# Attention energies with the keys spread over the heads instead of the queries, as 32-row by 64-query tiles in four PSUM banks, and a new order of the back stage

## The diff under test

- The keys are spread instead of the queries: `kd` holds, for each batch element, four copies of the keys (one for each head within a group of four), made by four VectorE operations in the stage of the first experts. The queries are no longer copied, and the buffer `qd` with its zeroing goes.
- A group of four heads lies in a strip of 32 rows. The energies of a group for one batch element are one product with K = 32 rows, 64 queries and 512 key columns. One energy task makes two units: two mask products, then four products on two strips and two halves of the output partitions, into two banks. There are four energy banks instead of two, and `prob` has four buffers.
- `w1_lo` is computed by GpSimd in the stage of the first experts, right behind each `w1_hi`.
- PSUM banks of the other tasks are dealt anew, with other waits: each half has banks of its own for queries and output, `e_x` no longer waits for the other half, the first `up` waits for the last exponential instead of half 1's `d_added`, and the last `down` writes its two tiles to two banks.
- The planner has a drain time for each engine, new task lengths, and so another order.

```diff
-        self.qd = sb("qd", [P, B, HEADS, S])
+        self.kd = sb("kd", [P, B, UP, KV])
+        self.w1_lo = sb("w1_lo", [P, E1, I1], F32R)
         self.v = sb("v", [P, B, HEADS, HD + 1])
         self.z = sb("z", [P, TILES, HEADS // 2, 2, HD])
         self.own = sb("own", [P, HEADS])
+        self.own4 = sb("own4", [P, UP])
...
-                elif what == "zero":
-                    if u < B:
-                        nc.gpsimd.memset(chip.qd[:, u], 0.0)
-                    else:
-                        nc.gpsimd.memset(chip.v[:, HB * (u - B):HB * (u - B) + HB], 1.0)
+                elif what == "ones":
...
-            def round_weights(experts):
+            def split_weights(experts):
 
                 for e in experts:
-                    nc.gpsimd.tensor_copy(chip.w1_hi[:, e, :], chip.w1[:, e, :])
+                    steps.done(nc.gpsimd.tensor_copy(chip.w1_hi[:, e, :], chip.w1[:, e, :]))
+                    nc.gpsimd.tensor_tensor(chip.w1_lo[:, e, :], chip.w1[:, e, :], chip.w1_hi[:, e, :].bitcast(F32), ALU.subtract)
 
             pool.wait_ge(sel_ready, 1)
             nc.gpsimd.tensor_tensor(selg[:], sel[:], aff_w[:, 0:TE].unsqueeze(2).broadcast_to([P, TE, CAP]),
                                     ALU.mult).then_inc(selg_ready, 1)
             pool.wait_ge(chip.ffn1_in, 32)
-            round_weights(range(E1))
+            split_weights(range(E1))
...
+            def spread_keys(j):
+                nc.vector.tensor_scalar(chip.kd[:, :, j, :], chip.ctx_t[:].rearrange("p (b k) -> p b k", k=KV),
+                                        chip.own4[:, j:j + 1], None, ALU.mult)
             def prepare_heads():
 
+                steps.done(nc.vector.tensor_reduce(chip.own4[:], chip.own[:].rearrange("p (r j) -> p j r", j=UP), AX_X, ALU.add))
                 dve.wait_ge(chip.mask_in, 32)
...
+                elif e >= E0 - UP:
+                    spread_keys(e - (E0 - UP))
...
+DRAIN = {"PE": 0.22, "ACT": 0.08, "DVE": 0.08, "POOL": 0.12}
+def plan(tasks, bonus, slack=0.02):
...
+    whole = {name: length + DRAIN[engine] for name, (engine, length, _) in tasks.items()}
...
+    rank = {name: way[name] + bonus(name) for name in tasks}
...
+GROUPS = HEADS // UP
+UNITS = TILES * GROUPS
 HU = UNITS // HALVES
...
-        u, t = k // HU, k // TPU
+        u, t, s = k // HU, k // GROUPS, k // 2
         before = lambda what, n: (what, k - n) if k >= n else None
-        add("energy", k, "PE", 1.1, ("spread_a", u), ("spread_d", u), before("prob", 2))
-        add("top", k, "DVE", 0.8, ("energy", k))
-        add("prob", k, "ACT", 1.0, ("top", k), before("probT", 2))
-        add("probT", k, "PE", 0.43, ("prob", k), before("probT_copy", 1))
-        add("probT_copy", k, "ACT" if k % 2 else "DVE", 0.55, ("probT", k), before("attend", 2))
-        add("attend", k, "PE", 1.1, ("probT_copy", k), before("attend", 1), ("rows", t - 1) if k % TPU == 0 and t else None)
-        if k % TPU == TPU - 1:
+        if k % 2 == 0:
+            add("energy", s, "PE", 1.6, ("q_copy", u), before("prob", 4), before("prob", 3))
+        add("top", k, "DVE", 0.7, ("energy", s), before("top", 1))
+        add("prob", k, "ACT", 1.15, ("top", k), before("prob", 1), before("probT", 4))
+        add("probT", k, "PE", 0.45, ("prob", k), before("probT_copy", 1))
+        add("probT_copy", k, "ACT" if k % 2 else "DVE", 0.6, ("probT", k), before("attend", 2))
+        add("attend", k, "PE", 0.82, ("probT_copy", k), before("attend", 1), ("rows", t - 1) if k % GROUPS == 0 and t else None)
+        if k % GROUPS == GROUPS - 1:
             add("rows", t, "DVE", 1.0, ("attend", k))
...
-        add("z", u, "PE", 0.45, ("rows", TPH * u + TPH - 1), ("q_copy", 1), other("d_add"))
+        add("z", u, "PE", 0.25, ("rows", TPH * u + TPH - 1), ("q_copy", u))
...
+        add("e_x", u, "PE", 0.25, ("e_norm", u))
...
-        add("project", u, "PE", 1.5, ("e_xT", u), other("scan"))
...
+        add("project", u, "PE", 0.87, ("e_xT", u), ("q_copy", 1), other("d_tanh"))
+        add("gates", u, "PE", 0.87, ("project", u), other("e_add"))
...
+        add("f_x", u, "PE", 0.25, ("f_norm", u), ("rows", TILES - 1), other("b2_add"))
...
-            add("up", u, "PE", 1.3, ("x_lo", u, e), earlier("gelu", 1), earlier("down", 2), e=e)
...
+            add("up", u, "PE", 1.42, ("x_lo", u, e), earlier("gelu", 1), earlier("down", 2), ("prob", UNITS - 1), e=e)
...
+            add("down", u, "PE", 1.8, ("gelu", u, e), earlier("answers", 2), ("e_add", HALVES - 1) if i == HALVES * E1 - 1 else None, e=e)
...
-    for e in range(E1):
-        add("w1_lo", e, "POOL", 1.25, ("spread_d", HALVES - 1), ("w1_lo", e - 1) if e else None)
-        for u in range(HALVES):
-            tasks[("up", u, e)][2].append(("w1_lo", e))
-    return plan(tasks)
+    first = lambda n: 12.0 if half_of(n) == 0 and n[0] not in EXPERTS else 0.0
+    return plan(tasks, first)[0]
...
-        prob = sb("prob", [P, 2, UP, KV])
-        probT = sb("probT", [P, 2, UP * P])
+        prob = sb("prob", [P, 4, UP, KV])
+        probT = sb("probT", [P, 2, 2, UP, S])
...
-        bank_e, bank_t, bank_o, bank_s = bk[0:2], bk[2], bk[3], bk[4]
-        bank_h, bank_y, bank_r = bk[0:2], bk[2:4], bk[4]
-        bank_xd, bank_pc, bank_go = bk[5], bk[6], bk[7]
+        bank_e, bank_t, bank_o = bk[0:4], bk[4], bk[5]
+        bank_d = bk[6:8]
+        bank_z = [bk[6], bk[4]]
+        bank_xe, bank_xd, bank_gc = [bk[6], bk[4]], bk[7], bk[6]
+        bank_h, bank_y, bank_r, bank_last = bk[0:2], bk[2:4], bk[5], bk[6]
+        by_batch = lambda bank: bank[:].rearrange("p (j g q) -> p g j q", g=2, q=S)
...
+        def answer_bank(i, t):
+            bank = bank_last if i == HALVES * E1 - 1 and t else bank_y[i % 2]
+            return bank[:, t * D:(t + 1) * D]
...
                 elif what == "energy":
-                    b, g = k // 2, k % 2
-                    if k % HU == 0:
-                        for spread in (qd_act, qd_dve):
-                            pe.wait_ge(spread[k // HU], 1)
+                    t, groups = k // 2, (2 * (k % 2), 2 * (k % 2) + 1)
+                    pe.wait_ge(q_sb[t // TPH], 1)
                     if k >= 2:
-                        pe.wait_ge(prob_ready, k - 1)
-                    e = bank_e[k % 2]
-                    nc.tensor.matmul(e[:], chip.ident_b[:], chip.mask_add[:].rearrange("p i k -> p (i k)"),
-                                     start=True, stop=False, skip_group_check=True)
-                    for i in range(UP):
-                        h0 = 2 * (UP * g + i)
-                        last = nc.tensor.matmul(e[:, i * KV:(i + 1) * KV], chip.qd[:, b, h0:h0 + 2, :].rearrange("p h q -> p (h q)"),
-                                                chip.ctx_t[:, b * KV:(b + 1) * KV], start=False, stop=(i == UP - 1),
-                                                skip_group_check=True)
+                        pe.wait_ge(prob_ready, 2 * (k - 1))
+                    for r in groups:
+                        nc.tensor.matmul(bank_e[r][:], chip.ident_b[:], chip.mask_add[:].rearrange("p j k -> p (j k)"),
+                                         start=True, stop=False, skip_group_check=True)
+                    for g in range(2):
+                        for r in groups:
+                            b, strip = 2 * t + g, slice(32 * r, 32 * r + 32)
+                            last = nc.tensor.matmul(bank_e[r][S * g:S * g + S, :], qT[strip, b // HB, (b % HB) * S:(b % HB + 1) * S],
+                                                    chip.kd[strip, b, :, :].rearrange("p j k -> p (j k)"), start=False, stop=(g == 1),
+                                                    skip_group_check=True)
                     last.then_inc(energy, 1)
...
+                    t, r = k // GROUPS, k % GROUPS
                     if k % 2:
                         pe.wait_ge(probT_sa, k // 2 + 1)
                     else:
                         pe.wait_ge(probT_sb, k // 2 + 1)
-                    if k % TPU == 0 and t:
+                    if r == 0 and t:
                         pe.wait_ge(z_ready, t)
-                    for i in range(UP):
-                        cols = (b % 2) * PAIRS * 2 * VW + (UP * g + i) * 2 * VW
-                        h0 = 2 * (UP * g + i)
-                        last = nc.tensor.matmul(bank_o[:, cols:cols + 2 * VW], probT[:, k % 2, i * P:(i + 1) * P],
-                                                chip.v[:, b, h0:h0 + 2, :].rearrange("p h f -> p (h f)"), start=True, stop=True)
+                    for g in range(2):
+                        for p in range(UP // 2):
+                            cols = (g * PAIRS + r * UP // 2 + p) * 2 * VW
+                            h0 = UP * r + 2 * p
+                            last = nc.tensor.matmul(bank_o[:, cols:cols + 2 * VW], probT[:, k % 2, g, 2 * p:2 * p + 2, :].rearrange("p j q -> p (j q)"),
```

(133 more changed lines are left out.)

95 lines of the change are left out of this document (41 added, 54 removed).

## What the kernel has to compute

```python
import jax, jax.numpy as jnp   # x: (64, 64, 128), ctx: (64, 128, 128); 16 heads of 8

def _L1_xattn_ref(values, keys, query, mask, values_weight, keys_weight, queries_weight, fc_weight):
    v, k, q = ... each reshaped to (n, len, HEADS, HEAD_DIM)
    v = jnp.einsum('nlhd,df->nlhf', v, values_weight)
    k = jnp.einsum('nlhd,df->nlhf', k, keys_weight)
    q = jnp.einsum('nqhd,df->nqhf', q, queries_weight)
    energy = jnp.einsum('nqhd,nkhd->nhqk', q, k)
    energy = jnp.where(mask == 0, jnp.float32(-1e+20), energy)
    attn = jax.nn.softmax(energy / jnp.sqrt(jnp.float32(EMBED_SIZE)), axis=3)
    out = jnp.einsum('nhql,nlhd->nqhd', attn, v).reshape(n, q_len, EMBED_SIZE)
    return jnp.einsum('nqd,df->nqf', out, fc_weight)

def _L1_attn_ref(x, ...):      # layer norm, W_in, causal convolution, silu, gates, linear scan, W_out, + x
    ...
def _L1_ffn_ref(x, ...):       # router takes the top 2 of 8; every expert is computed in full:
    for e in range(E):
        h = _layernorm(hidden_states, ln_g[e], ln_b[e])
        h = jax.nn.gelu(jnp.einsum('bld,di->bli', h, w1[e]) + b1[e], approximate=False)
        h = jnp.einsum('bli,id->bld', h, w2[e]) + b2[e]
        out = out + combine[..., e:e + 1] * h

x = x + _L0_xattn_ref(_layernorm(x), ctx, ctx, ...)
x = x + _L0_attn_ref(_layernorm(x), ...)
x = x + _L0_ffn_ref(_layernorm(x), ...)
x = x + _L1_xattn_ref(ctx, ctx, _layernorm(x), mask, ...)      # the change acts here
x = x + _L1_attn_ref(_layernorm(x), ...)
x = x + _L1_ffn_ref(_layernorm(x), ...)
```

## Baseline

| | us |
|---|---|
| median of 3 runs | 269.34 (268.9 to 271.2) |
| the profiled execution, span of its slowest core | 266.4 |
| the other cores of it | 260.1 to 266.0 |
| TensorE matmul busy | 197.7 (74%) |
| VectorE busy | 136.5 (51%) |
| ScalarE busy | 125.3 (47%) |
| GpSimd busy | 48.6 (18%) |
| GpSimd: the eight `w1_lo` operations (L1576), from 138.24 | 9.85 |
| GpSimd: idle before 121.49, after the stage of the first experts | 26.66 |
| VectorE: waits for TensorE ahead of the experts' products (L1040), seven | 14.8 |

### Its profile

How to read it: one execution, slowest core, us unless ns; L and a number is a source line. 1 busy time by engine, 2 the same in 40 slices (tenths; PEclk the granted TensorE clock), 3 DMA queues, 4 the chain that set the end, 5 groups by cost and what they waited for, 6 DMA issues and landing times.

```text
span 266.4 us, 3727 instructions; the slowest of 8 cores (260.1 to 266.4 us)
## 1 busy us (share of the span) xinstructions
PE 197.7 (74%) x1270; PEld 171.4 (64%) x1276; DVE 136.5 (51%) x417; ACT 125.3 (47%) x327; POOL 48.6 (18%) x102
## 2 busy tenths in 40 slices
PE   6562527574534699982479999969449999999993
PEld 6240313242214599981469999968439999999993
DVE  1347497869454425225472437683654836464321
ACT  1341644859404023332586446752128845666550
POOL 2403193203030520003029200100220002000000
PEclk9986555557555569998586899997957999999998
DMA  6999999000000000000000000000000000000000
GB/s 142 280 332 328 331 326 331 18 0 0 0 0 0 0 4 0 2 0 0 0 0 4 0 0 2 0 1 2 0 0 0 2 1 2 0 14 10 0 2 20
DMA packets 2920, 14.36 MB, mean 54 GB/s; under 512 B 324, under 2 KB 1622, under 8 KB 2134
## 3 DMA queue, kind: packets, MB, share of 16 engines
q1 hardware_dynamic: 2342, 13.26, 15.3%
q10 hardware_dynamic: 560, 0.87, 1.4%
HBM read 13.86 MB, written 0.26 MB: 53 GB/s over the span
## 4 chain that ended last, share of the span: by engine, by line
PE 41%; DVE 5%; ACT 5%; issue 2%; POOL 0%; DVEq 0%; ACTq 0%; POOLq 0%
PE d_bk L1440 11%; PE d_bk L1318 5%; PE d_bk L1343 4%; PE d_bk L1382 3%; PE d_bk L1425 3%; PE d_bk L1427 3%; PE d_bk L1426 3%; PE d_bk L1330 3%; ACT c_qd L1451 2%; ACT d_prob L1479 1%; PE d_bk L1372 1%; DVE d_xc L1641 1%; PE d_bk L1293 1%; PE d_bk L1314 1%; PE d_bk L1305 1%
## 5 line engine op out<-in xcount | busy, mean ns | idle before, releaser
L1542 ACT ACTIVATE d_h<-d_bk,c_w 128x256 f32<-128x256 f32 x64 | 25.1, 476 | 17.2 <-PE d_bk L1427 17.2
L1440 PE MATMUL d_bk<-c_w,d_h 128*128 128x128 f32 x256 | 30.9, 275 | 0.0
L1440 PEld LDWEIGHTS d_bk<-c_w,d_h 128*128 128x128 f32 x256 | 29.7, 192 | 0.2 <-ACT d_h L1542 0.2
L1318 PE MATMUL d_bk<-c_ctx_t,c_qd 128*128 128x128 f32 x128 | 19.9, 307 | 3.8 <-ACT c_qd L1451 3.1
L1479 ACT ACTIVATE d_prob<-d_bk,d_negtop 128x128 f32<-128x128 f32 x64 | 18.1, 375 | 9.0 <-DVE d_negtop L1612 5.8
L1425 PE MATMUL d_bk<-d_fT_hi,c_w_hi 128*128 128x256 f32 x64 | 20.4, 318 | 0.4 <-ACT d_h L1542 0.4
L1318 PEld LDWEIGHTS d_bk<-c_ctx_t,c_qd 128*128 128x128 f32 x128 | 19.8, 222 | 1.0 <-issue 0.2
L1612 DVE TENSOR_REDUCE d_negtop<-d_bk 128x4 f32<-128x512 f32 x16 | 11.0, 690 | 17.6 <-PE d_bk L1318 17.4
L1427 PE MATMUL d_bk<-d_fT_hi,d_w_lo 128*128 128x256 f32 x64 | 18.5, 288 | 0.0
L1426 PE MATMUL d_bk<-d_fT_lo,c_w_hi 128*128 128x256 f32 x64 | 18.4, 288 | 0.0
L1713 DVE SCALAR_TENSOR_TENSOR c_x<-d_bk,d_comb,c_x 128x128 f32<-128x128 f32 x32 | 9.7, 346 | 16.9 <-PE d_bk L1440 16.9
(11 more groups left out here) (273 smaller groups left out, 438.0 us busy)
## 6 DMA issues: line engine op xcount, KB each, us to landing
c_w<-ffn_w SPq DMA_DIRECT2D x2, 2048.0 KB, 22.1
c_gate<-ffn_gate SPq DMA_DIRECT2D x1, 2048.0 KB, 31.1
c_up<-ffn_up SPq DMA_DIRECT2D x1, 2048.0 KB, 36.5
c_down<-ffn_down SPq DMA_DIRECT2D x1, 2048.0 KB, 41.2
c_w<-pack SPq DMA_DIRECT2D x1, 1224.0 KB, 14.3
c_w<-pack ACTq DMA_DIRECT2D x1, 594.0 KB, 9.8
c_ctx_t<-ctxT SPq DMA_DIRECT2D x2, 256.0 KB, 7.6
c_ctx_n<-ctx SPq DMA_DIRECT2D x1, 512.0 KB, 11.0
```

The source lines that it names most:

```text
L1318: last = nc.tensor.matmul(e[:, i * KV:(i + 1) * KV], chip.qd[:, b, h0:h0 + 2, :].rearrange("p h q -> p (h q)"), chip.ctx_t[:, b * KV:(b + ...
L1440: last = nc.tensor.matmul(bank_y[i % 2][:, t * D:(t + 1) * D], h[:, i % 2, m, t * P:(t + 1) * P], chip.w2[:, e * M + m, :], start=(m == 0) ...
L1542: nc.scalar.activation(h[:, i % 2, m, :], pair(bank_h[m // 2])[:, m % 2, :], ACT.Gelu, bias=chip.weight("b1")[:, e * M + m:e * M + m + 1]) ...
```

## Forecast, written ahead of the run

TensorE was taken to bound the back stage wherever inputs are ready, so time is won only ahead of 200 us. 3.1 + 3 + 3 + 2 + 1.5 = 12.6 us off 269.3 gave about 257 us, between 249 and 264.

## Timing with the edit

Change in run time: +5.6%.

The kernel got slower: 282.66 us (281.1 to 283.58) against 269.19 us, a ratio of 1.056, 95% interval 1.051 to 1.060. The forecast was 257 us. But the cores do not agree with each other.

The account below looks back on a forecast made before the run.

Parts of the forecast that it names:

- The clock, "3 us back": Back stage, 140 to 150 us: TensorE's granted clock of 0.66 loses 3.4 us; 3 return as the preceding pause goes.
- The strongest other side, "the tiles run in turn, 271 us": Attention energies: small products run one after another, eight pairs cost 1.7 us more each, about 271 us; slower given 0.04.
- Energies, "0.5 us a pair": Attention energies: two to four small products run together, saving 0.5 us a pair; 2 of 4 us over eight pairs counted.
- Spreading, "3.1 and 3 us": ScalarE's eight spreading operations removed: 3.10 us wait before the first energies, and 3 of 3.40 us for half 1.
- Order, "1.5 us": Back stage, 190 to 200 us: separate banks and a dropped wait let the experts start earlier, 1.5 us gained.
- The work moved, "costs nothing": Four VectorE multiplications under the first expert stage and eight GpSimd subtractions moved to GpSimd's idle time: no cost.

## Looking back

### Why the prediction was wrong

The forecast was 257 us, faster; the kernel took 282.7 us, 5.6% slower than before. The main cause of the outcome: TensorE's granted clock. The attention begins at 1.2 GHz, after TensorE waited 4.05 us for the norm. With the energies computed by small products ("tiles") on 32 of 128 rows and 64 of 128 columns, two to four of the eight cores stay at 1.2 GHz; the two of the profiled execution stayed there for 78 us (120 to 198), through the attention and into the recurrent block behind it. Such cores take 278 to 282 us, where the others take 251 to 259. The slowest core is the time. Shown from four sides: with each energy product taken over all 128 rows in the same order of tasks, 0.85 us more per pair of units, no core stayed low and the kernel took 263.0 us; with the tiles untouched and 32 full-array products added, 261.1 us; with the tiles done twice, 294.7 us and seven of 16 cores low; with 18 products ahead of the attention, so that it begins at 2.4 GHz, 257.4 us against 267.9 for the kernel before in the same set of runs.

Point by point:

- **The clock, "3 us back".** The prediction took the clock's dip between 140 and 150 us (0.66 granted) as the price of a pause, and counted 3 us since the pause goes. This step failed, and with it the result: it gave every core back the upper level, and on 13 of 40, by their mean clock, it did not come up in the attention. The pauses did go: TensorE is busy 9.3 of the first 10 us and all of the next 50 on the core that took 279.3 us, and its granted clock is 0.50 throughout. A busy engine was taken for one whose clock comes up. Being counted as busy says that some product is in flight; here a tile covers 32 by 64 of 128 by 128, and four together half of it. On the cores that came up the term held: 1.00 instead of 0.66 from 140 to 150 us on core 0.
- **One course for all cores.** The prediction had one; there are two. On cores that came up within 15 us, the rest of the energies ran at 1.00, at 1.09 us for the products of a pair; on the others they lasted 1.98 us each time. The low cores stayed low for 31 us behind their last tile too, among transposes, products of 18 columns and projections, so the tiles alone are not what holds them there. Which core stays low is not settled. The cores stand at different times when the attention begins (first query product between 120.1 and 123.6 us), but neither the earliest nor the latest stayed low; the two that did began at 121.1 and 121.3, and a third core that began at 121.3 came up.
- **The strongest other side, "the tiles run in turn, 271 us".** The direction was right, the mechanism was not: eight records of 512 columns took 1.09 us, all four tiles together, against 3.5 in turn. The Trainium skill, "TensorE: Matmul & The Clock Gate", Part 3 (Measured speedup vs the span model), gives the span of such a pack as that of one product and about 4 ns for each further tile. The trace agrees in the main: one product alone would take about 0.87 us (two records of 0.43, from eight records of 256 columns in 1.73), the four took 1.09. The sum for this case left the 2 us gained on the energies in; without them it comes to about 272. No rival in the forecast was about tiles and the clock.
- **Energies, "0.5 us a pair".** Somewhat under-sized: 0.43 us of masks and 1.09 us of products, about 1.5 us, against 2.2 before, so 0.7. That holds at full clock. At the low clock a pair costs about 2.9 us, more than before at full clock.
- **Spreading, "3.1 and 3 us".** The waits are gone: on core 0 TensorE waits 0.45 us for the queries ahead of the first mask product, where it waited 3.10 us for the spread queries before. What that gave back was not isolated.
- **Order, "1.5 us".** No run isolates it. On core 0 the first expert product came 67.8 us after the first query product, instead of 75.5.
- **The work moved, "costs nothing".** Off by 1.9 us one way and 3.7 us the other. From the last output product of the recurrence to the first query product core 2 took 54.5 us before and 56.4 after. The GpSimd subtractions now run beside VectorE's small operations there, and VectorE also spreads the keys; which of the two costs it was not isolated. But the zeroing of the query buffer, which the prediction left out, is gone from the recurrence, whose last output product began at 64.1 us instead of 67.8. That the one is the cause of the other was not isolated either.
- **The sum on cores that came up.** The forecast took 12.6 us off the back stage, by rows of core 0. There the back stage, from the first query product to the end of the span, took 141.3 us before and 132.0 after, 9.3 less; another 4.2 us came ahead of it, for which nothing was counted. So core 0 gained 13.5 us in all, and that this lies near 12.6 is luck. On core 2 the same two figures are 6.6 us (138.6 to 132.0) and 1.8 us, 8.4 in all. The clock's share did not come back as a whole: the mean over core 2's span is 0.815 against 0.816 before, with gains (0.92 instead of 0.84 from 130 to 140 us) and losses (0.79 instead of 1.00 from 160 to 170). With 18 products ahead of the attention the kernel gains 10.5 us; the kernel before was not run with them, so how much of that belongs to the change is open. The cores left at 1.2 GHz took about 25 us more than the others.

That a core which is already at 2.4 GHz stays there through the tiles is shown (with the 18 products ahead, all eight cores of the profiled execution were at 1.00 from their first to their last energies, and 32 of 32 cores took under 257 us). What of rows, columns or both the granted clock follows is not separated: in the run with full rows each product still had 64 columns, but two ran side by side (1.94 us for what takes 3.5 in turn), so that the whole array had work.

### What to carry to other kernels

When products are cut into small tiles that run side by side, ask at which clock they start, before counting what they save: a stretch that follows a wait of TensorE may stay at the lower level however busy the engine is, here for 78 us on two of eight cores. Keep full-array products in the mix or run some ahead of it; 18 of them in TensorE's waits turned a loss of 5.6% into a gain of 3.6%. On a kernel timed by its slowest core, read the span and clock of every core first: 27 of 40 had become faster (251 to 259 us, where the cores of the kernel before took 259 to 267).

### What the runs showed of the hardware that was not expected

- TensorE, counted as busy for all of the 50 us from 130 to 180, was granted 0.50 for all of them, with tiles of 32 by 64 among the products until 168 us; more of the same tiles did not help (294.7 us), full-array products did (261.1 us).
- The level at which the tiles begin matters: from the first to the last energies eight of eight cores that began at 2.4 GHz held 1.00, while of eight that began at 1.2 GHz six came up and two stayed at 0.50.
- Beside GpSimd's writes VectorE took longer. Timeline of core 2, the kernel before, while GpSimd clears the query buffer (three operations), and the changed kernel at the same operation, where GpSimd fills a smaller buffer from 30.81 to 31.90 us; the same VectorE operation with nothing on GpSimd took 0.35 us:

```profile
31.07 2.73 POOL L687 MEMSET c_qd<- 128x1024 f32 x3
...
31.62 2.33 DVE L701 TENSOR_SCALAR b_loga<-b_sig,c_rate 128x256 f32<-128x256 f32 x1
```

```profile
31.36 0.69 DVE L700 TENSOR_SCALAR b_loga<-b_sig,c_rate 128x256 f32<-128x256 f32 x1
```

- The other way round, beside the subtractions that were moved, a VectorE operation on two elements a partition took 1.24 us, where it took 0.16 before:

```profile
99.19 1.27 POOL L950 TENSOR_TENSOR c_w_lo<-c_w,c_w_hi 128x512 fp32r<-128x512 f32 x1
...
99.24 1.24 DVE L1029 TENSOR_SCALAR c_half_b<-c_w 128x2 f32<-128x2 f32 x1
```

The Trainium skill, "SBUF — State Buffer", section "SBUF: two separate sides", says that VectorE and GpSimd share one pair of ports, which the first to start holds for its whole instruction while the other waits, for a VectorE operation in a two-port mode or one with two inputs in SBUF beside a GpSimd operation that reads SBUF. The trace agrees as to the waiting: both VectorE operations end with GpSimd's work beside them (at 33.95 against 33.80 us, and at 100.48 against 100.46). But the first outlasted three GpSimd instructions back to back and not one. No run here isolates it.
